# First expert layer begun with 8 tiles listed from the first 4 batches, and every second piece of cells added on GpSimd

## The diff under test

`early` (the first 8 tiles from batches 0 to 3) is now called for the first expert layer as well, in periods 5 and 6, so that semaphore `r_early` counts 1 there and 2 in the second layer; `tiles` always lists from tile 8 on, and the rows of batches 0 to 3 have a semaphore of their own, `xs_e`. TensorE, ScalarE and SyncE begin the layer once `r_early`, `xs_e` and all pieces have come. The counting, the slots and the list for the last batch run on VectorE between its evictions of the first tiles, in PSUM bank 6; GpSimd sends the last batch's rows after the first accumulation. The filler matmuls before the layer are gone. GpSimd adds the odd pieces (`POOLED`: 1 and 3 in its round 5, 5 and 7 in round 6, before it computes the scales of the next batch, and 9, 11, 13, 15 in round 7), VectorE the even ones, all of them within periods 5, 6 and 7. All 16 pieces go through the two stage buffers, even pieces in one and odd ones in the other; the five separate tail buffers are gone. Left out below: renamed semaphores, `yield` lines that cut the routing into smaller parts, and the branches of `tiles` for the old first layer.

```diff
+POOLED = {5: (1, 3), 6: (5, 7), 7: (9, 11, 13, 15)}
...
+        def add_piece(tensor_tensor, m, q):
+
+            k, x, e = KC - 1 - m // 4, P * (m % 4), slice(4 * q, 4 * q + 4)
+            return tensor_tensor(m_w[:, k, e, x:x + P], stage[m % 2].rearrange("p (r e) -> p e r", e=NE)[:, e],
+                                 w0_t[:, k, x:x + P].unsqueeze(1).broadcast_to([P, 4, P]), ALU.add)
...
-            fetch_of = {4: (0, 1), 5: (2, 3), 6: (4, 5, 6), 7: (7, 8, 9, 10)}
+
+            def next_m(*pieces):
+                for m in pieces:
+                    wait(sp, S2["m_done"][m % 2], m // 2)
+                    fetch_m(m)
+
             for b in range(NB):
                 if b == 4:
                     sp.wait_ge(S["mscat"], 16 * ST)
-                for m in fetch_of.get(b, ())[0:1 if b == 5 else 9]:
-                    wait(sp, S["m_done"], m - 1)
-                    fetch_m(m)
+                    next_m(0, 1)
+                if b == 6:
+                    next_m(4, 5)
                 if b + 2 < NB:
                     sp.wait_ge(S["bk"], uses(b)["p1"] + 1)
                     load_q(b + 2)
-                for m in fetch_of.get(b, ())[1:] if b == 5 else ():
-                    sp.wait_ge(S["m_done"], m - 1)
-                    fetch_m(m)
-                sp.wait_ge(S["s_pv"], 4 * b + 2)
+                if b == 5:
+                    next_m(2, 3)
+                if b == 6:
+                    next_m(6)
+                if b < NB - 1:
+                    sp.wait_ge(S["s_pv"], 4 * b + 2)
                 for c in (b, b + 1) if b == 6 else (b,) if b < 6 else ():
                     sp.dma_start(a0[c], x0[c]).then_inc(S["acc_z"], 16)
                     sp.dma_start(a1[c], zero[:, 0:T // P * D]).then_inc(S["acc_z"], 16)
                 if b in (1, 2):
                     e = 4 * (b - 1)
                     sp.dma_start(xs_end[:, e:e + 4, :], zero[:, 0:DX].unsqueeze(1).broadcast_to([P, 4, DX])).then_inc(S["zdone"], 16)
-
-            sp.wait_ge(S["s_dot"], 16 * NB)
-            for m in range(11, 16):
-                sp.dma_start(tail[m - 11], mst[:, KC - 1 - m // 4, 1024 * (m % 4):1024 * (m % 4 + 1)]).then_inc(S["m_tail"], 16)
+                if b == 6:
+                    next_m(7)
 
...
-            sp.wait_ge(S["r_ok"], 1)
+            next_m(8, 9)
+            sp.wait_ge(S["r_early"], 1)
             for t in (0, 2):
                 rows = rows_of(t)
-                sp.wait_ge(S["xs_sc"], 32 * NT)
+                sp.wait_ge(S["xs_e"], 64 * SEEN)
                 for s in BOTH:
                     fetch(rows[s], t + s, S4["l_in"][t + s])
-            zero_ends(sp, 1, range(NE // 2))
-            with sp.Fori(0, FP // 2 - 1) as h:
+            next_m(*range(10, 16))
+            for i in range(EARLY // 2 - 2):
+                rows0(i, 2 * (i % 2))
+            sp.wait_ge(S["r_ok"], 1)
+            sp.wait_ge(S["xs_sc"], 64 * (NB - SEEN))
+            with sp.Fori(EARLY // 4 - 1, FP // 2 - 1) as h:
                 rows0(2 * h, 0)
                 rows0(2 * h + 1, 2)
+            zero_ends(sp, 1, range(NE // 2))
...
+            def add_pooled(b):
+
+                for m in POOLED.get(b, ()):
+                    if m == 9:
+                        po.wait_ge(S["q_rp"], NT)
+                    if m == 13:
+                        po.wait_ge(S["acc_z"], 32 * NB)
+                    po.wait_ge(S2["mstage"][1], 16 * (m // 2 + 1))
+                    add_piece(po.tensor_tensor, m, 0)
+                    add_piece(po.tensor_tensor, m, 1).then_inc(S2["m_done"][1], 1)
...
                     over_rows(b + 1)
                     next_cells()
                     next_cells()
+                    add_pooled(b)
                     scales(b + 1)
                 next_cells()
                 for n in range(4):
                     if b >= 2:
                         if n == 0:
                             po.wait_ge(S["r_slot"], b - 1)
-                        send(a_rows, 2 * b - 4 + n // 2, n % 2, S["xs_sc"])
+                        send(a_rows, 2 * b - 4 + n // 2, n % 2, S["xs_e" if b - 2 < SEEN else "xs_sc"])
                     next_cells()
+                if b + 1 == NB:
+                    add_pooled(b)
             po.wait_ge(S["zdone"], 16 * 11)
-            for b in (NB - 2, NB - 1):
+
+            def last_rows(b):
...
             po.wait_ge(S["acc_z"], 32 * NB)
             po.dma_start(b1_rows, d["b1"].rearrange("(r p) -> r p", p=P)).then_inc(S["b1_d"], 16)
-            accumulate((d["acc0"], d["acc1"]), y_sb, S2["l_ye"], S2["l_st"])
+            sums = (d["acc0"], d["acc1"]), y_sb, S2["l_ye"], S2["l_st"]
+            last_rows(NB - 2)
+            accumulate(*sums, range(1))
+            last_rows(NB - 1)
+            accumulate(*sums, range(1, NTILE))
...
-            pe.wait_ge(S["s_ot"], 2 * NB)
-            half("h1", 2).then_inc(S["e_in"], 1)
-            half("a1", 3).then_inc(S["e_in"], 1)
-            idle(2, 7)
-            count(at, NB)
-            idle(15, 7)
-
-            pe.wait_ge(S["r_ok"], 1)
-            pe.wait_ge(S["m_done"], 16)
...
+                    if isinstance(i, int) and i == 0 and s == 0:
+                        count(at, NB, 6)
+
+            pe.wait_ge(bc, at["rt"])
+            turn_x0(0, 0, 0, 0)
+            pe.wait_ge(S["s_ot"], 2 * NB)
+            half("h1", 4).then_inc(S["e_in"], 1)
+            turn_x0(0, 0, 0, 1)
+            half("a1", 5).then_inc(S["e_in"], 1)
+            pe.wait_ge(S["r_early"], 1)
+            for x in range(2):
+                pe.wait_ge(S2["m_done"][x], 8)
+            layer0(0, 0, BOTH, BOTH)
+            layer0(0, 1, BOTH, BOTH)
+            with pe.Fori(1, EARLY // 4) as h:
+                layer0(h, 0, BOTH, BOTH)
+                layer0(h, 1, BOTH, BOTH)
+            pe.wait_ge(S["r_ok"], 1)
+            with pe.Fori(EARLY // 4, FP // 2) as h:
                 layer0(h, 0, BOTH, BOTH)
                 layer0(h, 1, BOTH, BOTH)
...
             def add_cells():
 
-                for m in range(16):
-                    k, r = KC - 1 - m // 4, P * (m % 4)
+                for m in range(0, 16, 2):
                     for q in range(2):
                         if q == 0:
                             if m == 12:
                                 ve.wait_ge(S["acc_z"], 32 * NB)
                                 ve.drain()
-                            if m < 11:
-                                ve.wait_ge(S2["mstage"][m % 2], 16 * (m // 2 + 1))
-                            else:
-                                ve.wait_ge(S["m_tail"], 16 * 5)
-                        e = slice(4 * q, 4 * q + 4)
-                        add = TT(m_w[:, k, e, r:r + P], stage_of(m).rearrange("p (r e) -> p e r", e=NE)[:, e],
-                                 w0_t[:, k, r:r + P].unsqueeze(1).broadcast_to([P, 4, P]), ALU.add)
+                            ve.wait_ge(S2["mstage"][0], 16 * (m // 2 + 1))
+                        add = add_piece(TT, m, q)
                         if q == 1:
-                            add.then_inc(S["m_done"], 1)
+                            add.then_inc(S2["m_done"][0], 1)
                         yield
 
...
+            adds, begun = add_cells(), early()
 
             def between(B, n):
                 if B == 0 and n < 4 or B in (1, 2) and n in (1, 3):
                     next(index)
-                if B in (5, 6):
-                    next(adds, None)
-                if B == 7:
-                    next(adds, None)
-                    next(adds, None)
+                if B == 5 and n > 0 or B == 6 and n != 2:
+                    next(adds)
+                if B == 7 and n < 4:
+                    next(adds)
+                    next(adds)
+                if B == 5 and n == 4:
+                    ve.wait_ge(S["mscat"], 16 * ST)
+                    next(begun)
+                if B == 6 and n in (2, 3):
+                    next(begun)
 
...
             at = uses(NB)
-            for _ in range(2):
-                next(adds, None)
             row_high(at, "h2", NT - 2, 0)
-            for _ in range(3):
-                next(adds, None)
             ve.wait_ge(S["e_in"], 1)
-            TS(lg[:, 1, :], ps[:, 2, D // 2:DG - D // 2], 50.0, -50.0, ALU.min, ALU.max).then_inc(S["e_lg"], 1)
+            TS(lg[:, 1, :], ps[:, 4, D // 2:DG - D // 2], 50.0, -50.0, ALU.min, ALU.max).then_inc(S["e_lg"], 1)
             for _ in choose(0):
                 pass
-            for _ in place0(at, NT - 2):
-                pass
-            ends()
-            for _ in tiles(0):
-                pass
-            for _ in adds:
-                pass
-            ve.wait_ge(S["xs_sc"], 32 * NT)
+            ve.wait_ge(S["xs_e"], 64 * SEEN)
+
+            def last_routing():
+
+                for _ in place0(at, NT - 2, 6):
+                    pass
+                yield
+                ends()
+                yield from tiles(0)
 
...
+                    next(iter(between), None)
```

(86 more changed lines are left out.)

## The program it belongs to

```python
x = x + ffn0(attention(x))          # x: 8 x 256 x 512 float32, 2048 tokens
x = x + ffn1(cond1(x))

def attention(x):                   # per batch: 256 queries, 8 heads, 4 kv heads of 64
    q, k, v = x @ Wq.T, x @ Wk.T, x @ Wv.T     # q, k: rms norm, rope
    ...                             # k, v go into a paged cache; window of 256 keys; softmax
    return o @ Wo.T

def ffn0(x):                        # x: 2048 x 512
    top_w, top_idx = top_k(clip(x @ gate_w.T, -50, 50), 2)     # 8 experts
    rw = softmax(top_w)
    weighted = (softmax(expert_atom_weights) @ atoms) * sigmoid(importance)   # 8 x 4096
    vals = einsum('tk,tks->ts', rw, weighted[top_idx])
    contrib = segment_sum((x[:, mask_idx % 512] * vals).T, mask_idx // 512, 512)
    return x @ W.T + contrib.T

def cond1(x): return x @ W1.T + (x @ A[adapter].T) @ B[adapter].T * scalings[adapter]
def ffn1(x):  ...                   # 8 experts, top 2, two 512 x 512 layers with a gelu between
```

## The kernel as it stood

| what | value |
|---|---|
| time, median of 3 runs | 1011.19 us (1009.72 to 1015.0) |
| span of the profiled execution | 1013.1 us |
| TensorE busy | 953.2 us, 94% |
| VectorE / ScalarE / GpSimd busy | 562.0 / 398.9 / 360.9 us |
| granted TensorE clock, 440 to 460 us | 0.74 (1.00 from 460 to 720) |
| one fetch of a piece of `m_buf` (512 KB), issue to landing, median | 4.3 us |
| last count of the routing on TensorE | 427.0 us |
| first transpose of the first expert layer | 447.4 us |

### Its profile

One profiled execution on the slowest core, in us unless ns is written; L12 is line 12 of the kernel. 1 busy time (PEld: TensorE's weight loads), 2 busy tenths in 40 slices (PEclk: granted clock), 3 DMA queues, 4 the chain that ended last, 5 costly groups with the idle time before them and its releaser, 6 DMA issues.

```text
span 1013.1 us, 18703 instructions
## 1 busy us (share of the span) xinstructions
PE 953.2 (94%) x4754; PEld 620.4 (61%) x4755; DVE 562.0 (55%) x2431; ACT 398.9 (39%) x1256; POOL 360.9 (36%) x475
## 2 busy tenths in 40 slices
PE   8998999997988989879999999999999999999997
PEld 3457565554555555534444447888767767767764
DVE  5777758887558789763433442556733333333332
ACT  3643366656555576201111111222524344334332
POOL 3576015666772351113343340333312221211212
PEclk9995699999898999979999999999999999999999
DMA  7864923345236355447898746994745445545431
GB/s 259 262 249 120 343 63 85 94 141 131 56 58 203 128 166 173 147 168 198 196 213 200 183 102 216 351 387 168 222 99 119 102 95 114 115 85 112 100 70 38
DMA packets 82065, 160.35 MB, mean 158 GB/s; under 512 B 17479, under 2 KB 22743, under 8 KB 80464
## 3 DMA queue, kind: packets, MB, share of 16 engines
q1 hardware_dynamic: 45712, 95.39, 28.9%
q0 software_dynamic: 24832, 42.71, 20.5%
q10 hardware_dynamic: 11456, 21.51, 6.5%
HBM read 102.17 MB, written 69.00 MB: 169 GB/s over the span
## 4 chain that ended last, share of the span: by engine, by line
PE 68%; issue 12%; DVE 11%; DMA 4%; DVEq 2%; SPq 1%; ACT 1%; POOL 1%; ACTq 1%; POOLq 0%
PE ps L730 55%; PE ps L736 4%; PE ps L785 2%; DVE R L1662 2%; DVE R L1686 2%; PE ps L792 1%; PE ps L804 1%; PE ps L742 1%; DMA R<-m_buf 1%; DVE R L1651 1%; DMA R<-rows 1%; DMA R<-in_x_t 1%; PE ps L1018 1%; PE ps L827 1%; PE ps L1020 1%
## 5 line engine op out<-in xcount | busy, mean ns | idle before, releaser
L730 PE MATMUL ps<-R 128*128 128x128 f32 (+4 forms) x2768 | 680.1, 401 | 6.4 <-ACT R L1324 1.4
L730 PEld LDWEIGHTS ps<-R 128*128 128x128 f32 x2768 | 416.3, 192 | 219.5 <-issue 202.4
L704 POOL DMA_INDIRECT out_x<-R,tok_i x39 | 60.6, 1554 | 228.0 <-DVEq L2126 138.3
L1324 ACT ACTIVATE R<-ps,inv_f 128x128 f32<-128x128 f32 x156 | 44.5, 368 | 174.8 <-PE ps L730 159.3
L633 POOL DMA_INDIRECT rows<-R,slot_i x64 | 63.8, 997 | 132.8 <-ACT lg L1288 62.8
L704 POOL DMA_INDIRECT acc<-R,tok_i x39 | 60.6, 1555 | 113.4 <-DVE R L2037 110.3
L736 PE MATMUL ps<-ident,R 128*128 128x128 f32 x440 | 66.5, 282 | 20.1 <-issue 7.2
L1146 ACT ACTIVATE R<-R,nmx 128x384 f32<-128x384 f32 x128 | 78.0, 614 | 17.4 <-DVE nmx L1651 13.4
L736 PEld LDWEIGHTS ps<-ident,R 128*128 128x128 f32 x440 | 53.4, 145 | 48.1 <-issue 33.2
L1651 DVE CUSTOM_DVE_ANT_0 R<-ps,R,q_scale 128x384 f32<-128x384 f32 x128 | 76.1, 614 | 9.2 <-issue 9.2
L1316 ACT ACTIVATE R<-R 128x2048 f32 x39 | 74.6, 1913 | 2.1 <-issue 2.0
(11 more groups left out here) (330 smaller groups left out, 976.9 us busy)
## 6 DMA issues: line engine op xcount, KB each, us to landing
R<-rows SPq DMA_DIRECT2D x78, 258.0 KB, 5.3
R<-in_b SPq DMA_DIRECT2D x39, 256.0 KB
m_buf<-R SPq DMA_DIRECT2D x8, 1024.0 KB, 13.8
R<-m_buf SPq DMA_DIRECT2D x16, 512.0 KB, 4.3
R<-in_fc ACTq DMA_DIRECT2D x16, 512.0 KB
R<-acc SPq DMA_DIRECT2D x32, 256.0 KB
R<-in_fc ACTq DMA_DIRECT2D x8, 1024.0 KB
R<-in_x_t SPq DMA_DIRECT2D x4, 1024.0 KB, 9.0
```

The lines of the kernel that those rows point to most:

```text
L704: po.indirect_dma_start(out=sums[s], out_offset=bass.IndirectOffsetOnAxis(ap=tok_i[:, s:s + 1], axis=0), in_=rows[s], in_offset=None, boun ...
L730: m = pe.matmul(out, lhs(k), rhs(k), start=(k == 0 and first), stop=(k == KC - 1 and last))
```

## A guess before measuring

The prediction took TensorE to bound the kernel. It summed 24 us saved before the layer, minus 11 for the attention stall and 1 for handovers, to 12 us less: 999 us, range 985 to 1009.

## On the chip

The kernel now needs 3.0% more time.

The kernel after takes 1042.75 us (median of 4, 1040.71 to 1044.39), the kernel before beside it 1010.46 us: ratio 1.030, 95% interval 1.0265 to 1.0343. It is 32 us slower, where 999 us (985 to 1009) had been forecast.

The account below looks back on a forecast made before the run.

Parts of the forecast that it names:

- 24 us go between attention and the layer: Between attention and the first expert layer: filler, idleness and the slow first tile go, saving 22 + 2 = 24 us.
- GpSimd's adds of pieces 5 and 7 delay the query scales of batch 7 and stall attention by about 11 us: Before period 7: scales ready near 395 us, VectorE needs them at 383.8, so attention stalls about 11 us.
- The later odd pieces end about when attention does: Last period: pieces 9, 11, 13, 15 run one after another on GpSimd, about 8 us each, ending about with attention.
- the way to be slower: Piece 7 comes near 392, later pieces each wait for GpSimd and stall VectorE; layer begins about 455; 1019 us; slower 0.07.
- Three us for two adds on GpSimd: GpSimd's adds of odd pieces: two take an estimated 3 us, where VectorE takes 1.0 us each.
- Four adds fewer on VectorE, balanced by the early list: Inside the attention periods: four VectorE adds saved, 1.0 us each, are balanced by the early list's small operations.
- 1 us for the first handovers of the layer: Start of the first expert layer: the first handovers cost 1 us.

## Afterwards

### Why the prediction was wrong

**Main cause.** Attention itself became 45.5 us longer (its last routing logits are read at 468.9 us and not 423.5), while the early start of the layer was worth 24.2 us. The lengthening has two sources, both in how the 16 pieces of cells of the first expert layer's matrix are fetched by SyncE and added by VectorE (even pieces) and GpSimd (odd pieces). With only SyncE's order changed, so that pieces 2, 4, 5, 7 and 8 are issued earlier, the ratio to the kernel before fell from 1.030 to 1.006. With only GpSimd's adds cut to one column (most odd cells are then left out of the output) it fell to 1.012. With both it was 0.995, and the last logits came at 429.0 us: together they are 39.9 of the 45.5 us. With all pieces back on VectorE, in the old order and buffers, and the early start kept, attention ended at 425.7 us. TensorE's clock fell with the waits: in the last three periods of attention it was 0.83, 0.85 and 0.78 of full speed, where it had been 0.91, 1.00 and 1.00, and TensorE was busy 14.6 us longer with about the same matmuls. How much of the 45.5 us goes through the clock no run separates.

**"24 us go between attention and the layer": right.** The time from the last logits to the multiplications of the layer's first tile fell from 26.2 us to 2.0 us, and that tile takes 3.6 us and not 5.67. The filler, the idle 7.2 us and the slow first tile did go.

**"GpSimd's adds of pieces 5 and 7 delay the query scales of batch 7 and stall attention by about 11 us", with nothing else charged to attention: the step that failed.** Attention lost 45.5 us. The step followed one wait at one place. The place was right: piece 7 is issued behind the copies, GpSimd waits 25.2 us for it and the scales come at 413.3 us. But VectorE at that point first waited 7.4 us for piece 8, which SyncE issues after piece 7, and only then 4.3 us for the scales; that the two add up to about 11 is luck. Putting the scales ahead of the adds moved the last logits forward by 6.1 us (ratio 1.0245, 1.0177 to 1.0313, for 1.030). The forecast never laid SyncE's order beside VectorE's for the other pieces. Piece 2 is now issued behind the input of the next queries and pieces 4 and 5 behind the copies of batch 5; those waits (9.2 and 2.8 us) came before the one that was counted, and the attention period of batch 6 already began 12.7 us late. Piece 7 was forecast to land near 386 us and landed at 404.5: the copies ahead of it were issued 18.4 us later than before (392.4 and not 374.0 us), and it took 9.2 us among them. SyncE had waited 32 us in front of these copies for the same period's attention to come far enough, so a late period makes its own pieces late.

**"The later odd pieces end about when attention does": they held attention back.** In the last period VectorE waited 4.1, 2.8 and 3.3 us for pieces 10, 12 and 14, each issued only after GpSimd had freed the buffer for the odd piece in front of it in SyncE's order. The period took 55.5 us from its first head to the last logits, 39.7 before. The forecast named this as the way to be slower, at 1019 us, and gave slower 7%.

**"Three us for two adds on GpSimd": right in length, wrong in price.** Most pairs take 3.0 us, two of them 3.7. The forecast charged it to GpSimd alone. But VectorE instructions that start beside it are lengthened: a scaling of 0.42 us took up to 3.34 us, a cast of 8 columns 3.16 us. Sixteen adds of 1.28 us put into the kernel before, whose results nobody waits for, cost 1.8% (1027.1 us against 1010.0) and made VectorE busy for 13.0 us more; 8.9 us of the loss stand in attention in the profiled execution, and where the rest is was not found. The Trainium skill says this on the page "SBUF — State Buffer", section "Who interferes with whom": the pair of ports that GpSimd and VectorE share is an exclusive lock, which a `tensor_scalar`, copy or cast from SBUF in a two-port mode and a two-input VectorE instruction beside a reading GpSimd instruction run into. The traces fit this: scalings (up to 3.34 us), a cast (3.16 us) and two-input adds (up to 2.26 us for 1.08) were lengthened, and the attention instruction that reads its scores from PSUM kept its 0.61 us between them. In which mode the scalings ran no trace shows.

**"Four adds fewer on VectorE, balanced by the early list": worth nothing, as forecast,** and small beside the 29.7 us that VectorE waited for pieces in the same periods.

**"1 us for the first handovers of the layer": mis-sized.** From the layer's first multiplications to the end the program took 570.4 us, 563.5 before: 6.9 us more, though the first tile took 2.1 less. GpSimd now sends the last batch's rows between two accumulations. Timeline of GpSimd, VectorE, SyncE and TensorE in the kernel after, 476 to 516 us:

```profile
478.02 0.99 POOL L650 DMA_INDIRECT rows<-R,slot_i  x1 [0.30 <-issue]
483.10 1.62 POOL L736 DMA_INDIRECT acc<-R,tok_i  x1 [0.30 <-issue]
488.80 0.15 DVE L2071 CAST tok_i<-tok_f 128x1 int32<-128x1 f32 x1 [4.31 <-DMA acc<-R,tok_i]
494.54 0.23 DVE L1881 TENSOR_SCALAR row_i<-ex_f,tot 128x16 int32<-128x16 f32 x1
496.55 15.98 SPq L452 DMA_DIRECT2D R<-rows  x8
499.76 0.65 PE L772 MATMUL ps<-ident,R 128*128 128x128 f32 x4 [1.89 <-DMA R<-rows]
515.14 5.39 PE L766 MATMUL ps<-R 128*128 x8 [3.11 <-ACT R L1300]
```

The second tile's result is ready at 479.3 us, its accumulation is issued at 483.1 behind the four sends, VectorE waits for it until 488.8, and the rest of the list, which VectorE makes between the tiles, comes at 494.5. SyncE fetches the ninth tile's rows after that and TensorE waits 1.9 us for them. At 512 us TensorE idled for another 3.1 us; after it the granted clock was 0.72 of full speed from 515 to 521 us, and one tile took 5.39 us and not 3.60. The kernel with all adds on VectorE shows 5 us of the same kind after an earlier start of 12 us. Its timed runs gained nothing (ratio 1.0008, 0.9973 to 1.0043); that its profiled execution is 7 us shorter than the one before lies within the spread of its ten executions, 1007 to 1022 us. So what an earlier start of the layer is worth in the time is less well shown than how far it moves the start.

### What to carry to other kernels

When loads are moved into a busy stage, write down the order of the queue that issues them beside the order of each engine that waits for them: here one load behind bulk copies held every later load of that queue, and moving five loads up gave back 25 us without touching any engine's work. Adds on GpSimd that read SBUF were not free beside attention: 16 of them, 20 us of GpSimd's time, made VectorE busy for 13 us more. A wait that is found may stand right behind another, so that removing the named one (for the query scales) returned 6 us and not 11.

### What the runs showed of the hardware

- A VectorE instruction could be held through two GpSimd instructions back to back: a scaling begun beside a pair of 1.5 us adds took 3.34 us. Beside eight adds in a row it took no more than 1.42 us, and two-input adds 2.03 us at most.
- GpSimd's add of 128 x 512 float32 took 1.52 us with its strided read of the stage buffer, and 1.28 us with plain rows; VectorE's took 1.08 us.
- A fetch of 512 KB took 4.3 us at the median before and 5.4 at the median after, up to 9.8 us where it ran among four copies of 512 KB.
